# A layer norm, attention and feed-forward layer on eight cores: one exponential wait per double step, a table of VectorE work, a bias through extra matmul rows, and constants loaded first

**Profile.** One profiled execution on the slowest core, in us unless ns is written; L12 is line 12 of the kernel. 1 busy time (PEld: TensorE's weight loads), 2 busy tenths in 40 slices (PEclk: granted clock), 3 DMA queues, 4 the chain that ended last, 5 costly groups with the idle time before them and its releaser, 6 DMA issues.

```text
span 1371.9 us, 29781 instructions; the slowest of 8 cores (1349.0 to 1371.9 us)
## 1 busy us (share of the span) xinstructions
PE 1171.9 (85%) x10898; PEld 480.3 (35%) x10912; DVE 566.3 (41%) x945; ACT 1122.5 (82%) x1190; POOL 97.8 (7%) x103
## 2 busy tenths in 40 slices
PE   1667999999899999999999999957787788878864
PEld 0444345335334434434434434412222223222221
DVE  6592232332233333333333233211265565565656
ACT  1345999999799999999999999969966889689933
POOL 1001000000100100100100000200012111021003
PEclk9998999999999999999999999989999989999985
DMA  9643101400500400400400000370002125025111
GB/s 247 154 142 74 13 10 32 71 10 10 93 10 10 94 10 10 94 10 10 87 18 10 3 14 8 60 186 9 9 9 63 70 61 203 9 70 194 40 40 61
DMA packets 72890, 79.79 MB, mean 58 GB/s; under 512 B 55729, under 2 KB 55858, under 8 KB 69682
## 3 DMA queue, kind: packets, MB, share of 16 engines
q0 software_dynamic: 36016, 49.81, 15.3%
q1 hardware_dynamic: 36160, 27.93, 7.7%
q10 hardware_dynamic: 578, 0.16, 0.1%
HBM read 65.43 MB, written 21.36 MB: 63 GB/s over the span
## 4 chain that ended last, share of the span: by engine, by line
PE 68%; DVE 10%; DMA 9%; issue 7%; ACT 6%; DVEq 0%; POOL 0%; SPq 0%; ACTq 0%; POOLq 0%
PE banks_ps L1064 15%; PE banks_ps L1081 15%; PE banks_ps L943 12%; PE banks_ps L955 9%; PE banks_ps L1048 8%; ACT PT_sb L886 6%; PE banks_ps L1092 3%; DMA wq_sb<-wqkv 3%; DMA zc_sb<-zd 2%; DMA zd<-zacc_sb 2%; DMA rd<-zr_sb 1%; DVE stats_sb L653 1%; DVE zacc_sb L603 1%; PE banks_ps L1008 1%; DVE stats_sb L654 1%
## 5 line engine op out<-in xcount | busy, mean ns | idle before, releaser
L886 ACT ACTIVATE PT_sb<-banks_ps,negB_sb 128x1024 bf16<-128x1024 f32 x1024 | 1051.7, 1132 | 119.0 <-PE banks_ps L1066 118.3
L1081 PE MATMUL banks_ps<-PT_sb,v_sb 128*64 128x512 bf16 x1024 | 322.7, 397 | 6.5 <-DVE pvs_sb L610 3.7
L1083 PE MATMUL banks_ps<-PT_sb,v_sb 128*64 128x512 bf16 x1024 | 322.9, 397 | 0.0
L1064 PE MATMUL banks_ps<-qT_sb,kT_sb 64*128 64x512 bf16 x768 | 238.3, 383 | 24.6 <-ACT PT_sb L886 23.3
L1066 PE MATMUL banks_ps<-qT_sb,kT_sb 64*128 64x512 bf16 x768 | 239.3, 384 | 0.0
L943 PE MATMUL banks_ps<-xhq_sb,wq_sb 128*64 128x512 bf16 x1536 | 200.4, 393 | 41.6 <-DVE xhq_sb L492 22.9
L1048 PE MATMUL banks_ps<-PT_sb,onesb_sb 128*32 128x512 bf16 x2048 | 138.7, 392 | 25.8 <-DVE zacc_sb L603 11.0
L1081 PEld LDWEIGHTS banks_ps<-PT_sb,v_sb 128*64 128x64 bf16 x1024 | 71.6, 108 | 206.4 <-issue 206.3
L943 PEld LDWEIGHTS banks_ps<-xhq_sb,wq_sb 128*64 128x64 bf16 x1536 | 93.4, 112 | 130.7 <-issue 82.5
L955 PE MATMUL banks_ps<-wq_sb,xhq_sb 128*128 128x128 bf16 x2048 | 132.5, 221 | 7.3 <-DVE zacc_sb L603 7.3
L955 PEld LDWEIGHTS banks_ps<-wq_sb,xhq_sb 128*128 128x128 bf16 x2048 | 115.9, 98 | 50.0 <-issue 50.0
(11 more groups left out here) (106 smaller groups left out, 833.8 us busy)
## 6 DMA issues: line engine op xcount, KB each, us to landing
PT_sb<-x SPq DMA_DIRECT2D x32, 512.0 KB, 5.6
zb_sb<-rd SPq DMA_DIRECT2D x64, 128.0 KB, 3.2
xhq_sb<-x POOLq DMA_DIRECT2D x16, 512.0 KB, 20.4
wq_sb<-wqkv POOLq DMA_DIRECT2D x24, 256.0 KB, 12.8
kv<-kT_sb POOLq DMA_DIRECT2D x6, 1024.0 KB, 5.0
kv<-v_sb POOLq DMA_DIRECT2D x6, 1024.0 KB, 9.5
kT_sb<-kv POOLq DMA_DIRECT2D x6, 1024.0 KB, 5.8
v_sb<-kv POOLq DMA_DIRECT2D x6, 1024.0 KB, 8.5
```

Source lines behind the costliest of these rows:

```text
L886: s.activation(out=PT_sb[:, (i % 16) * 1024:(i % 16) * 1024 + 1024], in_=score_ps[:, (i % 3) * 1024:(i % 3) * 1024 + 1024], func=AF.Exp, b ...
L1064: t.matmul(score_ps[:, o:o + 512], kT_sb[0:64, k0:k0 + 128], q[0:64, :], start=True, stop=True)
L1081: t.matmul(pv_ps[0:64, :], v_sb[:, vc:vc + 64], PT_sb[:, pt:pt + 512], start=a, stop=b, skip_group_check=True)
L1083: ins = t.matmul(pv_ps[64:128, :], v_sb[:, vc + 64:vc + 128], PT_sb[:, pt + 512:pt + 1024], start=a, stop=b, skip_group_check=True)
```

**Timings so far.**

- time, median of 3 runs: 1375.06 us (1374.24 to 1375.28)
- the profiled execution: its own time, span of its slowest core: 1373.61 us, 1371.9 us
- spans of the eight cores: 1349.0 to 1371.9 us
- TensorE busy (matmul): 1171.9 us (85%)
- ScalarE busy: 1122.5 us (82%), of it 1051.7 us in 1024 exponentials
- VectorE busy: 566.3 us (41%)
- GpSimd busy: 97.8 us (7%)
- first and last exponential: 127.7 us, 1307.3 us

**Reference program.**

```python
def attn(x, g, b, w_qkv, b_qkv, w_out, b_out):
    h = layernorm(x) * g + b                      # x: 4 x 4096 x 1024
    q, k, v = split_heads(h @ w_qkv + b_qkv)      # 16 heads of 64
    p = softmax(q @ k.T / 8)
    return x + merge_heads(p @ v) @ w_out + b_out

def ffn(x, Win, bin_, W1, b1, W2, b2, Wout, bout):
    s = x @ Win + bin_                            # 1024 -> 64
    h = relu(s[..., None] * W1 + b1)              # 64 x 16
    g = einsum('btmh,mh->btm', h, W2) + b2
    return g @ Wout + bout                        # 64 -> 1024

x = layernorm(x + attn(x, ...))
x = layernorm(x + ffn(x, ...))
```

**Change tried.**

- TensorE waits for the exponentials once at the start of a double step (for 2D+1 of them), where each of the two score blocks and each of the two V products had a wait of its own.
- VectorE's work for the tail in the last 128 double steps (statistics, first and second normalisation, x plus bias) is put down in a table with one operation per double step, behind the emptying of the bank. Before, the statistics of a tile followed its second half at once, and the two writes of the first normalisation followed each other. The order of the tail's units on TensorE changes too, with two empty places before the last "S".
- `bffo` was spread over 128 partitions and added by GpSimd to each normalised tile. Now it is split in three bf16 parts that become rows 64 to 66 of `wfo`, against three rows of ones in `gT`.
- The loads at the end of the first 384 double steps come in another order (bffo, bout and the residual ahead of the weights). VectorE's reciprocals come 8 double steps after the start of a run of 16 instead of 5, and the rest of that work 14 instead of 11.
- In the prologue GpSimd normalises one tile of four. `pack` and `ident` are loaded first in SyncE's queue, ahead of x; a constant that nothing reads is dropped.

```diff
+def normalised(j):
+    g = (j + 3) // 4
+    return j + 1 - g, g
...
+    u = o[0] + o[1][:3] + t[0][:2] + o[1][3:6] + t[0][2:] + [sg[0][0]] + h[0] + [sg[0][1]]
+    u += o[1][6:] + f[0] + t[1] + [sg[1][0]] + h[1][:5]
+    for k in range(3):
+        u += [o[2][k], h[1][5 + k]]
+    u += o[2][3:4] + [sg[1][1]]
+    u += o[2][4:6] + f[1][:2] + o[2][6:] + f[1][2:]
+    return u + t[2][:1] + [None] + t[2][1:3] + [None] + t[2][3:] + [sg[2][0]] + h[2] + [sg[2][1]] + f[2]
...
+def chore_steps():
+    at = {}
+    unit = {u: step_of(k) for k, u in enumerate(TAIL) if u}
+    def ready(c):
+        kind, s, tt = c
+        last = tt - tt % 2 + 1
+        if kind in "ab":
+            return unit["O", s, tt, "ab".index(kind)]
+        if kind in "cd":
+            return unit["F", s, tt, "cd".index(kind)]
+        if kind in "nx":
+            return at.get(("b", s, last), TOTAL) + 4 if kind == "n" else at.get(("n", s, tt), TOTAL)
+        if kind == "y":
+            return at.get(("d", s, last), TOTAL) + 4
+        return at.get(("y", s - 2, tt), TOTAL) + 9
+    def due(c):
+        kind, s, tt = c
+        if kind in "nx":
+            return unit["T", s, tt, 0] - 1
+        if kind == "r":
+            return unit["O", s, tt, 0] - 1 if s < 3 else TOTAL + 9
+        return ready(c) + (4 if kind in "abcd" else 6)
+    todo = [(k, s, tt) for s in range(3) for tt in range(4) for k in "abnxcdy"]
+    todo += [("r", s, tt) for s in (2, 3) for tt in range(4)]
+    for D in range(PHASE2, TOTAL):
+        now = [c for c in todo if ready(c) <= D]
+        if now:
+            c = min(now, key=due)
+            at[c] = D
+            todo.remove(c)
+    return at
...
+            wfo_sb, gT_sb = wq_sb[:, 4096:5120], wq_sb[:, 5632:6144]
+            parts_sb = x2T_sb[0:1, 0:3 * C]
...
+                    y.dma_start(out=pack_sb[:], in_=pack_h).then_inc(d_pack, 16)
+                    y.dma_start(out=ident_sb[:], in_=ident_h).then_inc(d_const, 16)
                     for j in range(32):
                         b = j % 8
-                        if j >= 8:
-                            y.wait_ge(v_xh, j - 7)
+                        if j >= 8 and j % 4 == 1:
...
                                         ).then_inc(d_sp[p % 2], 16)
+                    def normalise(j):
+                        s8 = j % 8
+                        g.wait_ge(a_rstd, j // 2 + 1)
+                        if j >= 8:
+                            g.wait_ge(t_xt, 2 * (j // 4) - 2)
+                        g.tensor_scalar(
+                            xh_sb[:, s8 * C:(s8 + 1) * C], xtile_sb[:, s8 * C:(s8 + 1) * C],
+                            mv_sb[:, 2 * s8:2 * s8 + 1], rstd_sb[:, s8:s8 + 1],
+                            op0=ALU.subtract, op1=ALU.mult).then_inc(g_xh)
                     weights(0)
                     weights(1)
+                    for j in range(1, 32, 4):
+                        normalise(j)
...
+                    g.dma_start(out=bffo_sb, in_=bffo[None, :]).then_inc(d_bf, 16)
+                    g.dma_start(out=boutbc_sb, in_=bout.partition_broadcast(128)
+                                ).then_inc(d_bo, 16)
+                    residual(0)
+                    residual(1)
...
-                            (wfo_sb, wfo),
-                            (boutbc_sb, bout.partition_broadcast(128)),
-                            (bffobc_sb, bffo.partition_broadcast(128))):
+                            (wfo_sb[0:64, :], wfo)):
                         g.dma_start(out=dst, in_=src).then_inc(d_wt, 16)
...
+                    g.wait_ge(v_bf, 5)
+                    for k in range(3):
+                        g.dma_start(out=wfo_sb[64 + k:65 + k, :],
+                                    in_=parts_sb[:, k * C:(k + 1) * C]).then_inc(d_wt, 16)
...
-                    def add_bias(s, tts):
-                        for tt in tts:
-                            g.wait_ge(v_x2, 4 * s + tt + 1)
-                            g.tensor_tensor(utile(s, tt), utile(s, tt), bffobc_sb,
-                                            op=ALU.add).then_inc(g_b)
...
+                    def split_bias(k):
+                        part = parts_sb[:, (k // 2) * C:(k // 2 + 1) * C]
+                        if k == 0:
+                            v.wait_ge(t_m, MISC["V", 7, 7] + 1)
+                            v.memset(wfo_sb[64:128, :], 0.0)
+                            v.memset(gT_sb[64:128, :], 0.0)
+                            v.wait_ge(d_bf, 16)
+                        else:
+                            v.wait_ge(v_bf, k)
+                        if k % 2 == 0:
+                            v.tensor_copy(part, bffo_sb).then_inc(v_bf)
+                        else:
+                            v.tensor_tensor(bffo_sb, bffo_sb, part,
+                                            op=ALU.subtract).then_inc(v_bf)
...
+                    def chore(c):
+                        kind, s, tt = c
                         n = 4 * s + tt
-                        m, r = 16 + 2 * (n % 8), 8 + n % 8
-                        ut = utile(s, tt)
-                        v.tensor_scalar(ut, ut, mv2_sb[:, m:m + 1], rstd2_sb[:, r:r + 1],
-                                        op0=ALU.subtract, op1=ALU.mult).then_inc(v_out)
+                        if kind == "a":
+                            v.wait_ge(v_m, MISC["O", s, tt, 0] + 1)
+                            half_stats(s, tt, 0, v_st1, 0)
+                        elif kind == "b":
+                            v.wait_ge(v_m, MISC["O", s, tt, 1] + 1)
+                            half_stats(s, tt, 1, v_st1, 0).then_inc(v_bn1)
+                            v.wait_ge(v_bn1, n + 1)
+                            join_stats(s, tt, v_st1, 0)
+                        elif kind == "n":
+                            v.wait_ge(a_rs1, n // 2 + 1)
+                            if s >= 1:
+                                v.wait_ge(t_m, MISC["T", s - 1, tt, 0] + 1)
+                            scaled(x2bf(tt), s, tt, 0)
+                        elif kind == "x":
+                            scaled(utile(s, tt), s, tt, 0).then_inc(v_x2)
+                        elif kind == "c":
+                            v.wait_ge(v_m, MISC["F", s, tt, 0] + 1)
+                            half_stats(s, tt, 0, v_st2, 16)
+                        elif kind == "d":
+                            v.wait_ge(v_m, MISC["F", s, tt, 1] + 1)
+                            half_stats(s, tt, 1, v_st2, 16).then_inc(v_bn2)
+                            v.wait_ge(v_bn2, n + 1)
+                            join_stats(s, tt, v_st2, 16)
+                        elif kind == "y":
+                            v.wait_ge(a_rs2, n // 2 + 1)
+                            scaled(utile(s, tt), s, tt, 16).then_inc(v_out)
+                        else:
+                            x_plus_bias(s, tt)
...
-                            v.wait_ge(g_b, 4 * s + tt + 1)
+                            v.wait_ge(v_x2, 4 * s + tt + 1)
                             v.tensor_tensor(uh, misc_ps, uh, op=ALU.add).then_inc(v_m)
-                        if kind == "O" and nh:
-                            v.wait_ge(v_m, MISC[u] + 1)
-                            tile_stats(s, tt, v_bn1, v_st1, 0)
-                        if kind == "F" and nh:
-                            v.wait_ge(v_m, MISC[u] + 1)
-                            tile_stats(s, tt, v_bn2, v_st2, 16)
-                    def tail(k):
-                        if 0 <= k < len(TAIL):
-                            read_tail(TAIL[k])
-                        for s in range(3):
-                            for tt in range(4):
-                                if SLOT["O", s, tt, 0] == k + 1:
-                                    x_plus_bias(s, tt)
-                                if norm_slot("O", s, tt) == k:
-                                    first_norm(s, tt)
-                                if norm_slot("F", s, tt) == k:
-                                    v.wait_ge(a_rs2, (4 * s + tt) // 2 + 1)
-                                    second_norm(s, tt)
-                        if 90 <= k < 94:
-                            x_plus_bias(3, k - 90)
                     for D in range(TOTAL):
                         if D and D % RUN == 0:
@@ -734,13 +806,20 @@
                             read_sums(u[1])
                         elif u and D < PHASE2:
                             read_unit(D // DSTEPS + 1, u)
-                        if D == PHASE2:
-                            tail(-1)
-                        elif D > PHASE2 and D % 4:
-                            tail(slot_at(D))
-                        if D >= RUN and D % RUN == 5:
+                        elif u:
+                            read_tail(u)
+                        if D in CHORE_AT:
+                            chore(CHORE_AT[D])
+                        if PHASE2 - 20 <= D < PHASE2 - 15:
+                            split_bias(D - (PHASE2 - 20))
+                        if D == PHASE2 - 15:
```

(72 more changed lines are left out.)

87 lines of the change are left out of this document (29 added, 58 removed).

**Forecast.** The prediction took TensorE to bound the first 384 double steps (busy 147.70 of 150 us) and neither TensorE nor ScalarE to be full in the last 128; 3 + 18 + 6 + 1 = 28 us gave 1347 us, range 1318 to 1372.

**After the run.** Run time went down by 2.8%.

The changed kernel took 1336.83 us (median) where the kernel before took 1374.65 us: a ratio of 0.9723, with a 95% interval of 0.9707 to 0.974, or 38 us less. The profiled execution has spans of 1321.5 to 1333.3 us on its eight cores, against 1349.0 to 1371.9 us before.

The account below looks back on a forecast made before the run.

Parts of the forecast that it names:

- 3 us for the single wait: First 384 double steps, bound by TensorE: one wait for exponentials instead of four takes little, counted as 3 us.
- 6 us for later reciprocals at the end of the weight loads: End of the first 384 double steps: three double steps more of slack for the softmax sums' HBM trip give back 6 us.
- The term of 18 us for the table: Last 128 double steps: VectorE empties the bank after one operation, giving back about 18 of ScalarE's 56.0 us idle.
- the 1 to 2 us of the prologue and the last tail: Prologue and last tail: less VectorE work and no GpSimd bias may give 1 to 2 us; summed as 1.
- its rival: Loop: single wait delays scores, spread-out chores delay units; tail gains nothing, loop loses about 8 us: 1383 us; slower at 0.11.

**Why the prediction was right in its way and too small.**

The forecast was 1347 us in a range of 1318 to 1372, and the measured time was 1336.83 us, against 1374.65 before. The direction and the range held; 28 us were forecast and 38 came. Two of the four terms fell (3 us for the single wait, 6 us for later reciprocals at the end of the weight loads), and the largest part of the gain had been put down to another cause. That the sum came as near as it did is in part luck: what the fallen terms lacked was made up by gains that were not in it.

Below, D counts the 512 double steps of the loop, and the time of a stretch of them is the median of the eight cores in one profiled execution.

**The main cause is the move of two constants.** VectorE's reciprocals of the softmax sums went from the 5th to the 8th double step of a run of 16, and the normalisation behind them (`finish`) from the 11th to the 14th. The kernel before with this move alone took 1347.17 us, 24 us less by the ratio to the runs of the kernel before beside it (0.9828, interval 0.9802 to 0.9854); the changed kernel without it took 1348.69 us, 12 us more than with it by the medians and 15 us by the ratios to before. That is the largest part either way, but in the changed kernel hardly larger than that of GpSimd's adds below: 11 us by the medians, 14 by the ratios. At the 11th double step `finish` stood right ahead of the emptying of the bank that holds the sums, and TensorE does all its side work through that one bank. So TensorE waited 1.05 us in each of seven pairs of heads; with the move alone D 16 to 335 went from 703.9 to 696.7 us. In the tail TensorE waited up to 5.02 us, 3.08 of them for `finish`; the granted clock then fell to 0.50 and eight matmuls took 3.59 us. With the move alone that wait was 1.9 us, and the last 128 double steps went from 325.8 to 316.1 us. In the changed kernel the move does the opposite there, for a reason that stays open: they took 296.8 us without it and 302.4 with it. The earlier place of the reciprocals also made VectorE wait for the sums' trip through HBM, 13.5 us on the core that set the time, where D 16 to 335 took 710.8 us, 6.9 more than on the median core; with the move alone it took 696.8.

**The step that failed: slack for the sums only at the end of the weight loads.** The prediction gave 6 us to three double steps more of slack there. That stretch (D 336 to 383) took 104.9 us before and 104.3 after, and the trip through HBM takes 36.5 us in the chain of waits, against 37.1 before. The slack paid elsewhere: by keeping VectorE out of the way of the bank over the whole loop. The row for it was in the trace before (TensorE waiting for `zacc_sb`, 7 times, 1.0 us), and the waits of 5.0 and 4.1 us that the prediction itself used are behind the same bank.

**The term of 18 us for the table** (one operation of VectorE per double step in the tail) was a mixture. The last 128 double steps lost 23.4 us, more than the 18. But with the grouping of before put back, and the bias still in the matmul rows, they took only 9.3 to 9.6 us more (312.0 and 311.7 against 302.4 us); the order of the units didn't matter. Step by step from the kernel before, the move of `finish` gave 9.7 us in this stretch (to 316.1), what else the change does (GpSimd's adds taken away, the single wait, the order of the loads) 4.1 us net (to 312.0), and the table the last 9.6. In another order the shares differ, as the move's 5.6 us the other way in the changed kernel show.

**GpSimd's adds** had been left with the 1 to 2 us of the prologue and the last tail. Put back into the changed kernel, which then took 1347.82 us, they cost 12.2 us in the last 128 double steps, where loads and stores stand behind them in GpSimd's program: a restore of K and V came late and TensorE waited 3.3 to 4.7 us for it, and VectorE waited 8.0 to 15.3 us on the eight cores for residual loads instead of 6.0 to 8.9. With VectorE's work still grouped, all that was changed besides the table, the order of units and the two constants gave only the 4.1 us above. So the parts don't simply add.

**The single wait was given 3 us and cost about 8.** With the four waits put back the changed kernel took 1328.85 us, 8.0 less (a ratio of 0.9687 to before, whose interval overlaps with that of the changed kernel). D 16 to 335 took 698.6 us with one wait and 695.8 with four, on all cores alike, and the last 128 double steps 302.4 and 297.7. A wait that is already met when TensorE comes to it takes no time in the trace: 0.31 us from scores to V product with and without. The one wait asks for a later exponential at the head of the double step, and behind the 27 short units of side work in D 16 to 335 it holds the first scores about 0.1 us each. In the last 128 double steps TensorE waited 32.7 to 35.6 us for exponentials with one wait and 23.7 to 25.3 with four. The prediction saw that the later wait holds back the first score pair and counted nothing for it; its rival had the wait delay the scores, the tail gain nothing and the loop lose 8 us. The delay came about, at about that price. A tail that gains nothing did not.

**The prologue and the last tail** were given 1 us. The prologue (constants first, one tile of four on GpSimd) took 123.0 us on the median core after and 127.3 before, but 124.1 in the other kernel that left it as before; the five other kernels with the new prologue took 120.1 to 123.3. The old and the new prologues don't overlap, but only by 0.8 us, so a gain is likely and its size isn't shown. The stretch behind the loop gained nothing: 63.1 us against 62.4.

What stays open: why the sums' trip comes later on all cores when the move is undone in the changed kernel (711.3 us in D 16 to 335, against 703.9 before); why the tail of the changed kernel is faster without the move; and how much the new wait of VectorE for the last block's residual (8.9 us on the slowest core, with TensorE waiting 8.0) would give back if that work were put later. That wasn't tried.

**What to carry to other kernels.**

When one engine empties a bank that another engine's work goes through, look at what stands in its program right ahead of the emptying, and move what nobody waits for behind it: here two constants gave 24 us alone, and 12 beside the other parts. Take the short waits that repeat in a view of the waits (7 times 1.05 us) as seriously as the long ones. Merging waits that are already met saves nothing, and a merged wait asks for the latest of its conditions at the earliest of its places: here that cost about 8 us.

**What the runs showed of the hardware.**

A VectorE write of bf16 (128x1024) that takes 0.81 us alone (a row at 1021.96 us of the kernel before) took 2.06 us beside a GpSimd add of 128x1024 f32, and an attention write (128x512) 2.02 and 2.38 us instead of 0.49 (a row at 194.18 us). VectorE and GpSimd on core 2 of the kernel before:

```profile
1021.96 0.81 DVE L669 TENSOR_SCALAR wq_sb<-xhq_sb,mv_sb,rstd_sb 128x1024 bf16<-128x1024 f32 x1 [0.18 <-DVE mv_sb L658]
...
1024.73 0.69 DVE L687 TENSOR_TENSOR xhq_sb<-banks_ps,xhq_sb 128x512 f32<-128x512 f32 x1
1025.34 2.06 DVE L669 TENSOR_SCALAR wq_sb<-xhq_sb,mv_sb,rstd_sb 128x1024 bf16<-128x1024 f32 x1
...
1028.83 2.38 DVE L632 TENSOR_SCALAR attnT_sb<-pvs_sb,pack_sb 128x512 bf16<-128x512 f32 x1
```

```profile
1023.65 3.20 POOL L421 TENSOR_TENSOR xhq_sb<-xhq_sb 128x1024 f32<-128x1024 f32 x1 [137.63 <-DVE xhq_sb L671]
1028.26 2.66 POOL L421 TENSOR_TENSOR xhq_sb<-xhq_sb 128x1024 f32<-128x1024 f32 x1 [1.42 <-DVE xhq_sb L671]
```

The write at 1028.83 ended at 1031.21, just behind the end of the add (1030.92); the one at 1025.34 ended 0.55 us behind the end of its add. The Trainium skill's page "SBUF — State Buffer", section "SBUF: two separate sides", says that VectorE and GpSimd share a pair of SBUF ports, and that of a GpSimd operation and a VectorE operation that uses the pair (by its mode, or with two inputs in SBUF while GpSimd reads SBUF) the first to start holds it for the whole instruction while the other blocks. These rows agree, with 0.49 us turned into 2.38; and the operation at 1024.73, which reads one input from PSUM and one from SBUF, took its 0.69 us in the middle of the first add.

In the tail of the kernel before, a wait of 5.02 us on TensorE was followed by a granted clock of 0.50 (1.2 GHz) for the work behind it, so a wait on the bank was paid again in slower matmuls: eight of them took 3.59 us there.
